# A graph attention layer: the normalised rows of seven row blocks stored together at the end, instead of block by block

## The diff under test

`normed` takes the tile that it writes. For the first seven blocks GpSimd writes the normalised rows into the block's rows of `x_all`, where y stood, and not into `dev`. The seven stores on ScalarE's queue are gone. SyncE waits until both halves of the last piece of adj have landed and until seven blocks are normalised, and then stores the rows of all seven from `x_all` in one transfer of 1.8 MB; the store of the last block, from `dev`, follows on the same queue as before. VectorE's waits for the landing of a store (`dev_free`) become waits for GpSimd's `normed` (`out_ready`).

```diff
-        def normed(e):
-            return e.tensor_tensor(dev[:], dev[:], rstd.to_broadcast([P, T, F]), ALU.mult)
+        def normed(e, into):
+            return e.tensor_tensor(into, dev[:], rstd.to_broadcast([P, T, F]), ALU.mult)
...
             load_x(sp, 0)
+
+            for half in range(2):
+                sp.wait_ge(*landing(S - 1, pieces(S - 1)[-1][0], half))
+            sp.wait_ge(out_ready, S - 1)
+            sp.dma_start(out.rearrange("(n p e) f -> p n (e f)", p=P, e=HALF)[:, 0:2 * (S - 1)],
+                         x_all[:, 0:2 * (S - 1)].rearrange("p n e f -> p n (e f)")).then_inc(rows_stored, 16)
             sp.wait_ge(last_out, 1)
-            sp.dma_start(out_rows[S - 1], flat(dev)).then_inc(dev_free, 16)
-            sp.wait_ge(dev_free, 16 * S)
+            sp.dma_start(out_rows[S - 1], flat(dev)).then_inc(rows_stored, 16)
+            sp.wait_ge(rows_stored, 16 * 2)
...
-                        normed(nc.gpsimd).then_inc(out_ready, 1)
+                        normed(nc.gpsimd, block_rows(s - 1)).then_inc(out_ready, 1)
...
-            def rows_out(s):
-                hold(act, out_ready, s + 1)
-                act.dma_start(out_rows[bass.ds(s, 1)].rearrange("s p g w -> p (s g) w"), flat(dev)).then_inc(dev_free, 16)
...
-                    if c == 7 and not first:
-                        rows_out(s - 1)
...
                         if s > 1:
-                            dve.wait_ge(dev_free, (s - 1) * 16)
+                            dve.wait_ge(out_ready, s - 1)
...
-            dve.wait_ge(dev_free, (S - 1) * 16)
+            dve.wait_ge(out_ready, S - 1)
...
-            normed(nc.vector).then_inc(last_out, 1)
+            normed(nc.vector, dev[:]).then_inc(last_out, 1)
```

More of the change, by code:

```diff
@@ L146, in gat_layer @@
         y_ready, seed_ready = sem("y_ready"), sem("seed_ready")
-        out_ready, dev_free = sem("out_ready"), sem("dev_free")
+        out_ready, rows_stored = sem("out_ready"), sem("rows_stored")
         last_out = sem("last_out")
```

## What the kernel has to compute

```python
h = x @ W
f1 = h @ a[:64, 0]
f2 = h @ a[64:, 0]
e = leaky_relu(f1[:, None] + f2[None, :], 0.01)
e = where(adj > 0, e, -1e12)
y = x + elu(softmax(e, axis=1) @ h)
out = (y - mean(y)) / sqrt(var(y) + 1e-5)      # over the 64 features
```

## Where the time went without the edit

| | us |
|---|---|
| median of three runs | 680.96 (680.56 to 681.49) |
| the profiled execution's own time | 680.56 |
| its span | 678.8 |
| TensorE matmuls, busy | 617.0 (91%) |
| ScalarE, busy | 570.8 (84%) |
| VectorE, busy | 545.6 (80%) |
| GpSimd, busy | 255.2 (38%) |
| TensorE waited for a piece of adj, in sum | 28.8, 20 times |
| issue of the last load of adj | 582.4 |
| issue of the last store | 675.0 |

### Profiler output for the unedited kernel

The page is one execution under the profiler, slowest core; times in us unless marked ns, Lnnn a source line. Parts: engine busy times, 40 slices in busy tenths (PEclk is TensorE's granted clock), DMA queues, the critical chain, the costliest instruction groups (busy, mean ns, idle before and its releaser), DMA issues.

```text
span 678.8 us, 23333 instructions
## 1 busy us (share of the span) xinstructions
PE 617.0 (91%) x10472; PEld 611.6 (90%) x10472; DVE 545.6 (80%) x954; ACT 570.8 (84%) x597; POOL 255.2 (38%) x340
## 2 busy tenths in 40 slices
PE   5789998998989998999989998899999999999990
PEld 5689998998989998999989998899899999999990
DVE  4688776888868896788968888688887889788976
ACT  3799885999769995899949998599979999699940
POOL 4299941620251219712215102443135244521020
PEclk9899999999999999999999999999999999999996
DMA  9999999999999999999999999999999999999930
GB/s 173 108 109 109 109 109 108 109 108 109 119 109 109 108 109 119 108 109 109 110 119 108 109 109 112 115 110 109 107 117 107 108 107 108 118 107 104 102 41 18
DMA packets 52183, 72.87 MB, mean 107 GB/s; under 512 B 1904, under 2 KB 28528, under 8 KB 52080
## 3 DMA queue, kind: packets, MB, share of 16 engines
q0 software_dynamic: 47520, 67.11, 100.8%
q10 hardware_dynamic: 3248, 2.92, 1.5%
q1 hardware_dynamic: 1312, 1.31, 0.6%
HBM read 270.57 MB, written 2.10 MB: 402 GB/s over the span
## 4 chain that ended last, share of the span: by engine, by line
PE 72%; POOL 9%; DMA 8%; DVE 4%; another core or an unknown queue 3%; issue 2%; ACT 1%; ACTq 0%; DVEq 0%
PE acc L927 55%; PE turned L911 14%; DMA marks<-in_adj_dram 7%; POOL parts L270 2%; POOL parts L266 2%; POOL sums L265 2%; PE acc L864 2%; PE acc L892 1%; POOL tree L420 1%; DMA w_in<-in_L_gnn_W_dram 1%; PE acc L885 1%; POOL tree L429 1%; POOL marks L388 1%; DVE f1row L613 1%
## 5 line engine op out<-in xcount | busy, mean ns | idle before, releaser
L538 ACT ACTIVATE signs<-f1row,f2huge 128x1024 fp8e4<-128x1024 f32 x512 | 540.8, 1150 | 13.6 <-DVE edges L672 10.4
L927 PE MATMUL acc<-parts,edges 128*128 128x130 f16 x8192 | 509.4, 220 | 6.3 <-DVE edges L672 3.2
L927 PEld LDWEIGHTS acc<-parts,edges 128*128 128x128 fp8e5 x8192 | 477.1, 98 | 7.7 <-DVE f1row L613 4.3
L672 DVE TENSOR_TENSOR edges<-turned,signs 128x512 int32<-128x512 int32 x256 | 176.7, 690 | 101.6 <-PE turned L911 94.7
L911 PE MATMUL turned<-ident,marks 128*128 128x128 bf16 x2048 | 156.7, 220 | 30.6 <-DMA marks<-in_adj_dram 28.8
L699 DVE TENSOR_TENSOR seen<-turned,seen 128x512 int32<-128x512 int32 x256 | 174.3, 681 | 0.0
L678 DVE TENSOR_TENSOR edges<-turned,edges 128x512 int32<-128x512 int32 x256 | 174.2, 681 | 0.0
L388 POOL DMA_DIRECT2D marks<-in_adj_dram x90 | 68.7, 766 | 238.7 <-PE turned L911 232.2
L911 PEld LDWEIGHTS turned<-ident,marks 128*128 128x128 bf16 x2048 | 125.7, 98 | 33.9 <-issue 20.0
L503 ACT COPY raw<-acc 128x390 f32<-128x390 f32 (+1 forms) x48 | 18.4, 457 | 63.7 <-PE acc L927 62.8
L321 POOL TENSOR_TENSOR tiny<-tiny 128x8 f32<-128x8 f32 x21 | 4.2, 198 | 53.2 <-DVE tiny L316 52.1
(11 more groups left out here) (116 smaller groups left out, 194.8 us busy)
## 6 DMA issues: line engine op xcount, KB each, us to landing
marks<-in_adj_dram POOLq DMA_DIRECT2D x46, 1024.0 KB, 53.3
marks<-in_adj_dram POOLq DMA_DIRECT2D x28, 512.0 KB, 59.5
marks<-in_adj_dram POOLq DMA_DIRECT2D x16, 256.0 KB, 67.1
out_dram<-dev ACTq DMA_DIRECT2D x7, 256.0 KB, 10.2
x_all<-in_x_dram SPq DMA_DIRECT2D x1, 1024.0 KB, 5.6
x_all<-in_x_dram ACTq DMA_DIRECT2D x1, 1024.0 KB, 6.9
out_dram<-dev SPq DMA_DIRECT2D x1, 256.0 KB, 2.6
w_in<-in_L_gnn_W_dram ACTq DMA_DIRECT2D x2, 16.0 KB, 4.7
```

Of the source, the lines that this page charges most:

```text
L538: nc.scalar.activation(signs8[:, d % 4, :, c], f1row[:, side], ACT.Relu, bias=f2huge[:, 2 * d + c:2 * d + c + 1], scale=HUGE, saturate=Fal ...
L672: nc.vector.tensor_tensor(pos32[:, d % 4], turned32[:, d % 2], signs32[:, d % 4], ALU.bitwise_and) \
L927: last = nc.tensor.matmul(at(kind, k), made[:, d % 4, P * k:P * k + P, c], parts[:, t, kind], start=(d == 0 and c == 0 and k == k0), stop= ...
```

## On the chip

Faster: a run takes 0.84% less time than it did.

| | before | after |
|---|---|---|
| median of four runs, us | 680.77 (680.56 to 681.49) | 675.16 (674.71 to 675.74) |
| profiled execution, us | 680.56 | 674.71 |
| its span, us | 678.8 | 672.9 |

The ratio is 0.9916, with a 95% interval of 0.9899 to 0.9933: 5.6 us less at the medians, 4.6 to 6.9 us by the interval. The profiled executions differ by 5.9 us, as their spans do.

The account below looks back on a forecast made before the run. The prediction took adj's load stream to bound the kernel, TensorE close behind: 681.0 - 6.0 for seven displaced stores = 675.0, set at 675.4 us for an overlooked stall. Range 673.8 to 679.0 us; faster 0.87, same 0.08, slower 0.05.

Parts of the forecast that it names:

- The stream of adj bounds the kernel, TensorE is close behind.: Load of adj: fills the 16 DMA engines (100.8% of the span) at 108 to 109 GB/s; TensorE waits only now and then.
- A store in the stream costs 0.85 us, seven cost 6.0.: Seven 256 KB stores in adj's stream: each displaces 92 KB of adj, 0.85 us at 109 GB/s, 6.0 us for seven.
- The landing time of a store: Seven stores from 177.3 to 648.0 us: about 9.2 us each to land.
- TensorE can use nearly all of it.: TensorE's late stalls for adj: they allow 6.2 us from 611.4 us, about 6 from 488.3; last pieces start near 648.6.
- The joint store runs about 10 us and meets nothing.: Behind the stream: 1.8 MB store starts near 648.6 us, takes about 10 us; last store, some 20 us after, meets nothing.
- The bad case: Joint store drains at 9.2 us per 256 KB, 64 us behind 648.6, delaying the last store: about 718 us; slower 0.05.
- a stall that might be overlooked: Allowance in the sum for an overlooked stall: forecast set at 675.4 us in place of 675.0.

## Review

### Why the prediction was right

The main cause: the seven block stores stood in the stream of adj, which keeps the DMA engines full and sets the end, and each took 0.8 us of it. Behind the stream they cost nothing that can be measured. The kernel went from 680.77 to 675.16 us; with the stores put back into the stream on ScalarE's queue, and the new buffer and waits kept, it took 680.73 us; with six of the seven blocks stored by SyncE in one transfer inside the stream, 680.18 us.

- *The stream of adj bounds the kernel, TensorE is close behind.* Right. Adj's packets fill the 16 DMA engines (100.8% of the span before). The end follows the last piece of adj in both traces: TensorE waits for it, starts on it at 654.54 us before and at 648.68 us after, and from there both take 24.2 to 24.3 us. TensorE's busy time did not move (617.0 and 617.2 us); its wait for adj fell from 28.8 to 23.2 us. The Trainium skill says in "DMA: Bandwidth & Descriptors", section "Issuing engines are not separate DMA queues", that DMAs started by ScalarE, SyncE and GpSimd run on the same 16 engines and interleave; the trace agrees: with six blocks stored together inside the stream, adj on GpSimd's queue lost 0.53 MB while the store of 1.57 MB ran on SyncE's.
- *A store in the stream costs 0.85 us, seven cost 6.0.* Right; the medians give 5.6, and 6.0 lies within the interval of 4.6 to 6.9. It was read from the rate: a slice with a store moved 170 KB more than its neighbours, the store has 262 KB, so 92 KB of adj gave way. Two traces confirm it: behind five stores adj was 0.45 MB further on without them, 0.09 MB each, and making every store twice took another 0.55 MB behind six. In time, six stores cost 5.0 us (joint transfer inside the stream 680.18 us, against 675.17 with seven transfers behind it), 0.83 us each. Seven cost 5.6 us, 0.8 each (680.73 against 675.17). That the seventh costs less would fit: it was issued at 648.0 us, where the DMA engines are only 0.6 to 0.8 busy. But the difference is within the noise, and no run isolated it. The landing time of a store, which the prediction read as 9.2 us, is the median of all eight; the page has 10.2 for the seven in the stream. The price did not rest on it.
- *The gain comes from where the stores stand, not from their form or the waits.* The prediction took this for granted by summing only displaced bytes. The runs show it: seven small stores behind the stream, 675.17 us; one large store of six blocks inside it, 680.18 us, though ScalarE issues none there, so its issues are not the cause either; small stores inside it, with the new buffer and waits, 680.73 us. Every store made twice brought the kernel before from 681.14 to 686.15 us.
- *TensorE can use nearly all of it.* Right. At each late stall of TensorE for adj the prediction added the lead that the removed stores give there to the later stalls that could be saved: 6.2 us from the stall at 611 us, about 6 from the one at 488, so next to nothing stood between these limits and the 6.0 it forecast. The traces bear this out. The piece behind the stall near 488 us was turned at 489.92 us before and at 486.47 after, 3.45 us earlier (3.4 forecast), and the last piece 5.9 us earlier; the rest came from stalls that went away. TensorE still waits 0.46 us for the last piece, so the stream still decides, but only just: without that wait the chain behind it runs over ScalarE (22.8 us from 584 us on) and TensorE.
- *The joint store runs about 10 us and meets nothing.* Right. It landed 7.2 us after its issue at 648.6 us, and the last store was issued at 669.1 us. With the joint store left out the kernel took 675.28 us, the same. The bad case, a joint store that drains at 9.2 us per 256 KB, 64 us in all, did not come, and the runs show no such pace even beside adj: the time from issue to landing of one small store does not add up over a large one. Six blocks stored together inside the stream landed in 24.5 us, 4.1 us for each 256 KB; seven separate stores behind it took at most 4.5 us each.

The forecast of 675.4 us was 0.2 us off. It had taken 0.4 us off the gain for a stall that might be overlooked, and no such stall appeared. That this made up for the difference between 6.0 and 5.6 us is luck: the kernel before had medians from 680.77 to 681.14 us in its sets of runs, so the gain is not known to 0.4 us.

### What to carry to other kernels

In this kernel the load stream keeps the DMA engines full and sets the end, and a small store inside it was charged to the end at about its own transfer time, though no engine waited for the store itself. Where the same holds, and the tail behind the last load is long enough (here 20 us against 7) and there is room on chip (here x's own rows), keep the results and store them there. Price it before you move it: compare the rate of a slice with a store to its neighbours, and subtract the rise from the store's bytes, and divide what is left by the stream's rate. Then look at the next engine's waits late in the stream, since they cap what the earlier landing can bring: here that cap is nearly reached, with 0.46 us of such waiting left at the end. Whether to join the stores did not matter: 675.16 us joined, 675.17 us in seven.

### What the runs showed of the hardware

The joint store alone in the queues wrote at about 346 GB/s. The traffic of the changed kernel from 640 to 660 us, in slices of 0.5 us:

```profile
DMA  6765666666666552000899999999971000000000
GB/s 53 58 54 49 51 51 53 51 51 52 50 51 53 49 69 21 2 0 0 291 342 352 346 346 352 344 346 352 336 252 43 0 0 0 0 0 0 0 0 0
```

At that rate 262 KB take 0.76 us, close to what a store takes out of the stream: it costs about its own transfer time. Inside the stream the joint store and adj moved equal numbers of packets: from 574 to 592 us 1,402 packets of store and 1,404 of adj, 80 and 77 GB/s, while adj alone writes 107. The packets are equal in number and not in time: adj's took 81.4% of the 16 engines' time and the store's 28.6% (they overlap, so the sum is over 100%). A packet of the store takes about a third of the time of one of adj, whose 1 KB written is 4 KB read. Turn by turn, the rates of 107 and 346 GB/s alone would give 82 GB/s each (an estimate: 107 times 346, over their sum), close to what was seen. Whether the engines themselves or the memory behind them set adj's 107 GB/s, no run separates. The Trainium skill says in "DMA: Bandwidth & Descriptors", section "Queues, rings and completion order", that an engine goes round its queues packet by packet; the even shares agree with it. They do not test how much an engine takes at a turn, since the packets that the profile counts (about 1 KB on both sides) need not be the page's.

The stream does not end at full speed: the same two lines show adj's last 8 us at mostly 49 to 58 GB/s with the engines 0.5 to 0.7 busy, although all of it had been issued long before. The kernel before does the same, in the traffic from 600 to 660 us (slices of 1.5 us; the slice of 132 holds its seventh store):

```profile
GB/s 107 105 104 105 118 102 103 102 104 103 111 102 103 103 103 109 103 103 103 103 110 103 103 102 103 111 103 103 98 77 55 52 132 59 86 67 1 0 11 0
```

The cause was not tried; it is the next place to look in this kernel.
